# Third layer of a graph network: one 128-row tile of 64 fetched row by row by SyncE and ScalarE

## Chip, core and metric

One core of a Trainium2 chip runs one program. The metric is the time in microseconds from the launch to the end on that core; lower is better. The engines are TensorE (PE), VectorE (DVE), ScalarE (ACT), GpSimd (POOL) and SyncE (SP). POOL, ACT and SP can issue DMAs. A gather (an indirect DMA, whose row numbers lie in SBUF) is issued by POOL.

## What is computed

Four layers over a graph of 12500 nodes and 400000 edges sorted by destination, each behind a layer norm. The third, which the change touches, is

```python
h = x[row]                                   # row = src
h = jnp.concatenate([h, edge_attr], axis=1)  # 64 + 32
h = jax.nn.relu(h @ W1 + b1)                 # 128 wide, for each of the 400000 edges
h = h @ W2 + b2
agg = scatter_mean(h, col, x.shape[0])       # mean over the edges of a node
g = jax.nn.relu(jnp.concatenate([x, agg], axis=1) @ W3 + b3)
return g @ W4 + b4
```

The kernel first computes a table `r_table` of 12500 rows of 128 floats, x @ W1[:64] + b1 for each node (512 bytes a row). For an edge it needs the row of its source, plus edge_attr @ W1[64:].

## The kernel before

Edges are cut into 3125 tiles of 128. Four tiles are a slot (782 slots), 16 slots a cycle; the 64 tiles of a cycle give the change its name. In the third layer each slot n runs through these steps, on buffers that rotate by n % 4:

- SP loads the slot's edge attributes (`even_attributes`, L584) once `l2_pre` says that the product of slot n - 4 is done.
- POOL waits for the indices of the slot (`l2_idx`), then issues 4 gathers, one a tile, from `r_table` into `rows` (L735).
- PE multiplies the attributes (`pre2`, L2099, 8 matmul instructions) into PSUM and posts `l2_pre`. It may start slot n once slot n - 2 is joined.
- DVE joins (`join2`, L1555): it waits for the gathered rows and for `l2_pre`, adds the two, 128 x 512, and posts `l2_joined`.
- ACT applies relu (L902) and then casts the indices of slot n + 4 (L763), which lets POOL go on: it can be four slots ahead of DVE.
- PE sums the edges of slot n - 2 with one-hot matrices (`sum_even`, L2156), which needs its relu, its one-hot matrix and that DVE has added up slot n - 4.
- DVE adds the sums of slot n - 3 to the accumulator (`gather_even`, L1653) and builds the one-hot matrix for slot n + 1 (L1193). So in DVE's order the adding up of slot n - 3 stands behind the join of slot n.

Beside this, from slot 16 on, finished pairs of node blocks go through the rest of the layer (`node`), and from cycle 6 on PE already works on the fourth layer (`unit`, L2178, 14 matmuls in 14 of 16 slots), for which SP loads strips of an adjacency matrix, 448 KB each (L604). The order on each engine is written out by hand: `cycles` calls for each of 16 slots `slot`, `unit`, `node`, in loops over the cycles. There are 47 full cycles after the first (numbers 1 to 47), and 14 slots more.

SP's part of a slot is, word for word:

```python
if not isinstance(n, int) or n >= SLOTS:
    sp.wait_ge(S("l2_pre"), n + (1 - SLOTS))
...
if 0 <= n < UNITS:          # n = j - 2
    w, group, v = unit_of(g, i, n, part)
    sp.wait_ge(S("l3_unit"), w + 1)
```

## Time and profile before

| what | value |
|---|---|
| time, median of 3 runs | 13436.48 us (13432.38 to 13449.73) |
| the profiled execution | 13444.4 us, span 13442.6 us |
| third layer's loop (first to last gather) | about 8105 to 13298 us of the span |
| gathers in it (L735) | 3128, mean 951 ns each |
| joins in it (L1555) | 782 |
| instructions in all | 226040 |

A profile row names the line, engine, operation and tile of a group, its count, its busy time and mean length, and then the idle time of the engine just before it with what ended that wait. "remote" there means that the profile cannot tell whose event ended the wait. Starts in a timeline are microseconds from the start of the span. The ends of matmuls are modelled, those of other engines' instructions are not.

### The profile page before, as it was taken

Reading aid. Unit: us, or ns where it says so; the run is one execution under the profiler, and the core shown is the slowest. Engines: PE = TensorE matmul, PEld = TensorE weight load, DVE = VectorE, ACT = ScalarE, POOL = GpSimd, SP = SyncE. Lnnn points to the kernel's source line nnn. Section 1 sums busy time; section 2 is a strip of 40 time slices with the busy share of each in tenths; the row PEclk is TensorE's granted clock in tenths of the full one; section 3 lists DMA queues with packets and bytes.
Section 4 is the critical chain, followed back from the end, with each engine's and each line's share of the span. In section 5 each row is a group of like instructions: output and inputs, shape, how many; then the busy total and the mean of one; then the engine's idle time right before and its main releaser. Section 6 shows DMA issues by size and latency. Waiting matters only on the chain.

```text
span 13442.6 us, 226040 instructions
## 1 busy us (share of the span) xinstructions
PE 9367.3 (70%) x64328; PEld 7884.2 (59%) x64329; DVE 6376.4 (47%) x13543; ACT 2696.5 (20%) x6328; POOL 6327.5 (47%) x6640
## 2 busy tenths in 40 slices
PE   4555656655566656553999996677777777777777
PEld 3444444444444444443999995566666666666666
DVE  6555555555555555555112223344444444444445
ACT  1333333333333333331000001111111111111110
POOL 4555555555555555553000005655555555555553
PEclk5666666666666666666999995566666766766668
DMA  2333333333333333334999992233334333333336
GB/s 72 111 120 117 116 120 122 120 117 114 121 120 123 121 118 121 117 122 136 355 355 348 378 378 66 56 109 109 111 110 110 108 109 109 111 109 110 110 109 192
DMA packets 916676, 1942.30 MB, mean 144 GB/s; under 512 B 204802, under 2 KB 604640, under 8 KB 865762
## 3 DMA queue, kind: packets, MB, share of 16 engines
q1 hardware_dynamic: 676304, 1603.67, 34.4%
q0 software_dynamic: 213392, 325.18, 10.2%
q10 hardware_dynamic: 26626, 9.63, 0.3%
q8 instruction: 112, 1.84, 0.1%
q14 instruction: 242, 1.98, 0.0%
HBM read 1493.04 MB, written 444.79 MB: 144 GB/s over the span
## 4 chain that ended last, share of the span: by engine, by line
PE 44%; another core or an unknown queue 21%; issue 18%; DVE 11%; DVEq 3%; ACT 2%; DMA 1%; ACTq 0%; SPq 0%; POOL 0%; POOLq 0%
PE ps L2079 12%; PE ps L1952 5%; PE ps L1994 5%; PE ps L2156 4%; PE ps L2178 4%; PE ps L2099 4%; PE ps L1973 3%; DVE oh L1193 2%; PE ps L1965 2%; PE ps L1982 2%; DVE oh_hot L1314 2%; DVE l_part L1685 1%; DVE big L1653 1%; DVEq L1645 1%
## 5 line engine op out<-in xcount | busy, mean ns | idle before, releaser
L677 POOL DMA_INDIRECT rows<-q_table,idx x3232 | 3064.3, 948 | 2605.4 <-ACT idx L807 1686.4
L735 POOL DMA_INDIRECT rows<-r_table,idx x3128 | 2974.0, 951 | 2226.7 <-ACT idx L763 1295.7
L824 ACT CAST xh<-ps 128x784 f32 (+1 forms) x1616 | 1339.5, 829 | 3410.0 <-remote 1841.8
L2156 PE MATMUL ps<-act,oh 128*128 128x128 f32 x6256 | 1418.1, 385 | 809.6 <-issue 423.6
L1555 DVE TENSOR_TENSOR act<-ps,rows 128x512 f32<-128x512 f32 x782 | 539.3, 690 | 2806.4 <-remote 2288.5
L2079 PE MATMUL ps<-big,ring 128*128 128x195 bf16 (+1 forms) x19208 | 1703.3, 248 | 183.7 <-issue 67.9
L2079 PEld LDWEIGHTS ps<-big,ring 128*128 128x128 bf16 x19208 | 1660.4, 98 | 202.8 <-issue 86.9
L2156 PEld LDWEIGHTS ps<-act,oh 128*128 128x128 f32 x6256 | 1178.7, 275 | 993.9 <-issue 550.3
L2178 PE MATMUL ps<-big 128*128 (+1 forms) x8764 | 1271.2, 312 | 297.9 <-issue 269.6
L2099 PE MATMUL ps<-w_e,ea 32*128 32x128 f32 x6256 | 1295.0, 356 | 211.4 <-issue 195.5
L1314 DVE TENSOR_TENSOR oh_hot<-ps,codes 128x1568 bf16<-128x1568 f32 x809 | 1428.4, 1766 | 0.0
L902 ACT ACTIVATE act<-act 128x512 f32<-128x512 f32 x782 | 492.5, 630 | 4598.3 <-DVE act L1555 3890.7
L1982 PE MATMUL ps<-ident,big 128*128 128x128 f32 x1616 | 480.9, 396 | 1329.1 <-issue 1044.1
L2178 PEld LDWEIGHTS ps<-big 128*128 128x128 bf16 x8764 | 1053.2, 127 | 458.4 <-issue 393.7
L2099 PEld LDWEIGHTS ps<-w_e,ea 32*128 32x128 f32 x6256 | 1072.7, 249 | 418.7 <-issue 395.9
L1952 PE MATMUL ps<-big,ohT 128*128 x9708 | 1249.6, 225 | 35.0 <-issue 33.6
L1994 PE MATMUL ps<-oh_hot,oh_low 128*128 128x196 bf16 x6464 | 1170.6, 325 | 30.7 <-issue 26.9
L1952 PEld LDWEIGHTS ps<-big,ohT 128*128 128x128 bf16 x9708 | 975.3, 106 | 362.2 <-issue 75.7
L1314 DVE TENSOR_TENSOR oh_low<-ps,codes 128x1024 bf16<-128x1024 f32 x809 | 987.2, 1220 | 345.9 <-PE ps L1994 219.6
L1297 DVE TENSOR_TENSOR big<-ps,rows 128x256 f32<-128x256 f32 x808 | 339.9, 421 | 1680.6 <-remote 1619.4
L1965 PE MATMUL ps<-ident,big 128*128 128x128 f32 x1616 | 466.8, 386 | 947.9 <-ACT big L837 773.8
L1982 PEld LDWEIGHTS ps<-ident,big 128*128 128x128 f32 x1616 | 265.1, 205 | 1407.3 <-issue 1401.6
(309 smaller groups left out, 8110.6 us busy)
## 6 DMA issues: line engine op xcount, KB each, us to landing
ring<-adjacency SPq DMA_DIRECT2D x196, 1792.0 KB
big<-adjacency SPq DMA_DIRECT2D x626, 448.0 KB, 7.7
ring<-adjacency SPq DMA_DIRECT2D x196, 1344.0 KB
adjacency<-xh SPq DMA_DIRECT2D x202, 896.0 KB
adjacency<-xh SPq DMA_DIRECT2D x202, 672.0 KB
rel_row<-step_rel SPq DMA_DIRECT2D x405, 256.0 KB
scan_table<-big SPq DMA_DIRECT2D x404, 256.0 KB
rows<-q_table,idx POOLq DMA_INDIRECT x3232
```

The source lines that it names most:

```text
L677: nc.gpsimd.indirect_dma_start(out=rows0[:, s, k, :], out_offset=None, in_=q_table, in_offset=bass.IndirectOffsetOnAxis(idx[:, s, k:k + 1] ...
L735: nc.gpsimd.indirect_dma_start(out=rows[:, s, k, :], out_offset=None, in_=r_table, in_offset=bass.IndirectOffsetOnAxis(idx[:, s, k:k + 1], ...
L824: nc.scalar.copy(adj_out[:, bass.ds(b % 2, 1), :, at:at + HALF_G * GROUP].rearrange("p o h (g j) -> p g (o h) j", j=GROUP), built[:, :, 0: ...
L1314: return vec.tensor_tensor(one_hots[:, (s + 1) % 2, :, :], ps[:, 3, at:at + width].unsqueeze(1).to_broadcast([PART, SLOT_G, width]), codes ...
L1952: ins = mm(ps[:, 0, k * D:(k + 1) * D], L0E["ohT"][:, s % 2, k * PART:(k + 1) * PART], p_split[:, bass.ds(got[k], 1), piece, :].rearrange( ...
L1965: ins = nc.tensor.transpose(ps[:, 1, j * PART:(j + 1) * PART], L0E["joined"][:, s % 2, j * PART:(j + 1) * PART], ident[:, :])
L1982: ins = nc.tensor.transpose(ps[:, 1, PAIRS_E + j * PART:PAIRS_E + (j + 1) * PART], L0E["scan"][:, s % 2, j * PART:(j + 1) * PART], ident[: ...
L1994: ins = mm(ps[:, 4 + g // 2, at:at + HOT], ADJ["oh_low"][:, s % 2, g, :], ADJ["oh_hot"][:, s % 2, g, :], start=True, stop=True)
L2079: ins = mm(ps[:, k // 2, 0:3 * width], RING["adj"][:, k // 2, source, :], t[:, source, :, :].rearrange("p k f -> p (k f)"), start=source = ...
L2099: ins = mm(ps[:, s % 2, k * HID:(k + 1) * HID], L2E["ea"][:, s, k, :], w_e[:, :], start=True, stop=True)
L2156: ins = mm(ps[:, 4 + s % 2, 0:HID], L2E["oh"][:, s, k, :], L2E["act"][:, s, k, :], start=k == 0, stop=k == SLOT - 1)
L2178: ins = mm(ps[:, 2 + k, o * 3 * D:(o + 1) * 3 * D], strip[:, o, h, :], NODE["pieces"][:, bass.ds(group * SRC_G + h, 1), :].rearrange("p o ...
```

## The change

In cycles 1 to 47 the last tile of the last slot (slot 15 of the cycle, tile 63) is no longer gathered by POOL, whose slot 15 then has 3 gathers. Instead its 128 rows of `r_table` are fetched by 128 DMAs of one row (512 bytes) each into a buffer of their own. SP and ACT each load a list of 64 row numbers from HBM into SBUF, load 4 or 5 at a time into registers, and issue one DMA for each. In ACT's program the rows 64 to 127 stand in slots 1 to 13 of the same cycle (5 in a slot, 4 in the last), each batch behind the slot's relu, index cast and node work. In SP's program rows 0 to 47 stand in slots 5 to 15 of the cycle, and rows 48 to 63 in slots 0 to 3 of the next one, each batch behind that slot's attribute load and strip load. DVE's join of slot 15 waits for all 128 rows too, and is made of two instructions (128 x 128 from the new buffer, 128 x 384 from the gathered rows). The new buffers lie in words of two existing tiles that were unused at this time.

```diff
+FETCH_J = CYCLE - 1
+FETCH_TILE = FETCH_J * SLOT + SLOT - 1
+FETCH_SP = 64
+FETCH_ACT = PART - FETCH_SP
+SP_FROM, ACT_FROM = 5, 1
+SP_ROWS = (4, 4, 4, 4, 0) + (5, 5, 5, 5, 4, 4, 4, 4, 4, 4, 4)
+ACT_ROWS = (0, 5, 5, 5, 5, 5, 5, 5, 5, 5, 5, 5, 5, 4, 0, 0)
...
+                    "fetch_sp": ("grains_loaded", 16), "fetch_act": ("steps_turned", 16), "fetched": ("steps_stored", 32)}
...
+        maps = sb("maps", [PART, 2 * STEP_COLS], I16)
+        block_row, tile_row = maps[0:1, 0:STEP_COLS], maps[:, STEP_COLS:]
...
+        fetch_at = EVEN_COLS // SLOT + 2 * PART
+        fetch_ids = maps[0:1, EVEN_COLS // SLOT:fetch_at].bitcast(I32)
+        fetched = maps[:, fetch_at:fetch_at + 2 * HID].bitcast(F32)
...
+        def fetch_list(eng, c, first, count, name):
+            eng.dma_start(fetch_ids[:, first:first + count], A["tile_table"][bass.ds(c * (CYCLE * SLOT) + FETCH_TILE, 1), first:first + count]
+                          ).then_inc(S(name), 16)
+
+        def fetch_rows(eng, first, count):
+            _, nodes = nc.values_load_multi_w_load_instructions(
+                fetch_ids[:, first:first + count], engines=[eng.engine], min_val=0, max_val=NODES - 1,
+                skip_runtime_bounds_check_because="a source of an edge is a node")
+            for k in range(count):
+                eng.dma_start(fetched[first + k:first + k + 1, :], r_table[bass.ds(nodes[k], 1), :]).then_inc(S("fetched"), 16)
...
+                after(1, j)
...
+                def fetch(c, j):
+                    if j < SP_FROM - 1:
+                        if not isinstance(c, int) or c > 1:
+                            fetch_rows(sp, FETCH_SP + sum(SP_ROWS[:j]) - sum(SP_ROWS[:SP_FROM]), SP_ROWS[j])
+                    elif not isinstance(c, int) or c < CYCLES:
+                        if j == SP_FROM - 1:
+                            fetch_list(sp, c, 0, FETCH_SP, "fetch_sp")
+                        else:
+                            if j == SP_FROM:
+                                sp.wait_ge(S("fetch_sp"), earlier("fetch_sp") + c * 16)
+                                sp.wait_ge(S("l2_joined"), c * CYCLE)
+                                sp.sem_inc(S("pool_begun"), 1)
+                            fetch_rows(sp, sum(SP_ROWS[SP_FROM:j]), SP_ROWS[j])
+                cycles(sp, slot, lambda p, j: None, strip, ((0, edge), (edge, LOOPED)), fetch)
...
-            def even_gathers(i, s):
+            def even_gathers(i, s, count=SLOT):
...
-                for k in range(SLOT):
+                for k in range(count):
...
-                with pool.Fori(0, EVEN // SLOTS) as i:
+                with pool.Fori(0, CYCLE // SLOTS) as i:
                     for s in range(SLOTS):
                         even_gathers(i, s)
-                for s in range(EVEN % SLOTS):
-                    even_gathers(EVEN // SLOTS, s)
+                with pool.Fori(1, CYCLES) as c:
+                    for j in range(CYCLE):
+                        even_gathers(c * (CYCLE // SLOTS) + j // SLOTS, j % SLOTS, SLOT - 1 if j == FETCH_J else SLOT)
+                for j in range(LEFT):
+                    even_gathers(CYCLES * (CYCLE // SLOTS) + j // SLOTS, j % SLOTS)
...
+                def fetch(c, j):
+                    if isinstance(c, int) and c == CYCLES:
+                        return
+                    if j == 0:
+                        fetch_list(nc.scalar, c, FETCH_SP, FETCH_ACT, "fetch_act")
+                    if j == ACT_FROM:
+                        act.wait_ge(S("fetch_act"), earlier("fetch_act") + c * 16)
+                        act.sem_inc(S("pool_begun"), 1)
+                    if ACT_ROWS[j]:
+                        fetch_rows(nc.scalar, FETCH_SP + sum(ACT_ROWS[:j]), ACT_ROWS[j])
+                cycles(act, slot, node, lambda g, i, j, part, first: None, after=fetch)
...
+                def join_even(c, j):
+                    n, s = c * CYCLE + j, j % SLOTS
+                    here = isinstance(c, int) and c == CYCLES or j != FETCH_J
+                    count = 16 * SLOT * (j // SLOTS + 1)
+                    if s != FETCH_J % SLOTS:
+                        dve.wait_ge(S(f"l2_rows{s}"), c * (16 * CYCLE) + count)
+                    else:
+                        dve.wait_ge(S(f"l2_rows{s}"), c * (16 * CYCLE - 16) + (count + (16 if here else 0)))
+                    dve.wait_ge(S("l2_pre"), n + 1)
+                    if not here:
+                        dve.wait_ge(S("fetched"), earlier("fetched") + c * (16 * PART))
+                        vec.tensor_tensor(L2E["act"][:, s, SLOT - 1, :], ps[:, s % 2, (SLOT - 1) * HID:], fetched, ALU.add)
+                    some = SLOT if here else SLOT - 1
+                    vec.tensor_tensor(L2E["act"][:, s, 0:some, :].rearrange("p k f -> p (k f)"), ps[:, s % 2, 0:some * HID],
+                                      rows[:, s, 0:some, :].rearrange("p k f -> p (k f)"), ALU.add).then_inc(S("l2_joined"), 1)
...
-                        join2(c * CYCLE + j, s, i)
+                        join_even(c, j)
```

SP's queue, at the place where its program has passed into slot 3 of a cycle (`ea` the attributes of that slot, `big` the strip; `sum_sum` is the semaphore `l3_unit`). Before:

```order
L584 ISA [waits l2_pre]
L584 DMA ea<-edge_attr_T 32x4x128
L600 REGISTER_ALU
L604 ISA [waits sum_sum]
L604 DMA big<-adjacency 128x2x896
L584 ISA [waits l2_pre]
```

Now (`maps` is the tile that holds the row numbers and the fetched rows; these are the last 4 rows of the tile of the cycle before):

```order
L612 ISA [waits l2_pre]
L612 DMA ea<-edge_attr_T 32x4x128
L628 REGISTER_ALU
L632 ISA [waits sum_sum]
L632 DMA big<-adjacency 128x2x896
L365 TENSOR_LOAD maps
L369 ISA
L369 DMA maps<-r_table 1x128
L369 ISA
L369 DMA maps<-r_table 1x128
L369 ISA
L369 DMA maps<-r_table 1x128
```

A fourth pair of L369 follows. Between the strip load and the next slot's wait, nine instructions are new.

DVE's queue at the join of slot 15. Before:

```order
L1553 REGISTER_ALU [waits l2_rows3]
L1555 TENSOR_TENSOR act<-ps,rows 128x512 [waits l2_pre]
L1645 ISA
L1645 TENSOR_LOAD block_row
```

Now (`steps_stored` is the semaphore `fetched`):

```order
L1736 REGISTER_ALU [waits l2_rows3]
L1738 ISA [waits l2_pre]
L1739 TENSOR_TENSOR act<-ps,maps 128x128 [waits steps_stored]
L1741 TENSOR_TENSOR act<-ps,rows 128x384
L1701 ISA
```

The join has a third wait, and its first instruction reads the fetched rows.

## Rows read from the trace of the kernel before

**Rows 1.** The page: busy time, then 40 equal slices in tenths.

```profile
PE 9367.3 (70%) x64328; PEld 7884.2 (59%) x64329; DVE 6376.4 (47%) x13543; ACT 2696.5 (20%) x6328; POOL 6327.5 (47%) x6640
...
POOL 4555555555555555553000005655555555555553
```

**Rows 2.** Groups by line, 8714 to 13110 us: busy, mean ns, idle before, releasers.

```profile
L735 POOL DMA_INDIRECT rows<-r_table,idx x2626 | 2495.6, 950 | 1901.3 <-ACT idx L763 1126.3 <-issue 775.1
...
L1555 DVE TENSOR_TENSOR act<-ps,rows 128x512 f32<-128x512 f32 x656 | 452.6, 690 | 2307.5 <-remote 1877.6 <-PE ps L2099 247.1 <-issue 175.9
```

**Rows 3.** Timeline 8508 to 8532 us: start, length, instruction, idle before.

```profile
8511.14 0.94 POOL L735 DMA_INDIRECT rows<-r_table,idx  x1 [4.69 <-ACT idx L763]
...
8516.22 2.07 PE L2099 MATMUL ps<-w_e,ea 32*128 32x128 f32 x8
...
8524.99 0.95 POOL L735 DMA_INDIRECT rows<-r_table,idx  x1 [0.31 <-issue]
8528.34 0.69 DVE L1555 TENSOR_TENSOR act<-ps,rows 128x512 f32<-128x512 f32 x1 [10.93 <-remote]
...
8529.74 2.08 PE L2156 MATMUL ps<-act,oh 128*128 128x128 f32 x8 [7.44 <-DVE big L1653]
...
8530.58 0.94 POOL L735 DMA_INDIRECT rows<-r_table,idx  x1 [4.65 <-ACT idx L763]
```

**Rows 4.** Timeline 6600 to 6640 us, second layer, no gathers.

```profile
6599.82 2.84 PE L2079 MATMUL ps<-big,ring 128*128 128x195 bf16 x31
...
6602.70 0.36 DVE L1497 TENSOR_REDUCE rows<-ps 128x65 f32<-128x195 f32 x1 [8.79 <-PE ps L2079]
```

**Rows 5.** Timeline from 9795 us, DVE and SP at a slot 15.

```profile
9798.77 0.69 DVE L1555 TENSOR_TENSOR act<-ps,rows 128x512 f32<-128x512 f32 x1 [4.00 <-remote]
9798.92 0.32 SPq L584 DMA_DIRECT2D ea<-edge_attr_T  x1
9799.50 0.40 SPq L604 DMA_DIRECT2D big<-adjacency  x1
```

**Rows 6.** Timelines of SP's queue: DMAs that write one partition or one row.

```profile
35.50 0.25 SPq L448 DMA_DIRECT2D b_agg<-L_gnn_b  x1
...
44.62 0.25 SPq L454 DMA_DIRECT2D step_rows<-block_row  x1
45.97 0.40 SPq L456 DMA_DIRECT2D st_idx<-step_rows  x1
...
6164.56 0.78 SPq L539 DMA_DIRECT2D xh<-x  x1
```

**Rows 7.** Single lines: min/median/max ns, first and last start.

```profile
L345 SPq TENSOR_LOAD <-bad_row x1: 590/590/590, 6180.2 to 6180.2; - x1
...
L1645 DVEq TENSOR_LOAD <-block_row x782: 282/286/353, 8143.9 to 13318.3; - x196
...
L584 SPq FUSED_REGOPS  x748: 51/60/65, 8108.5 to 13200.7; - x187
L584 SPq MOVE ea<-edge_attr_T x748: 29/29/423, 8108.6 to 13200.8; - x187
...
L1716 DVE TENSOR_TENSOR xh<-xh,ps x33: 280/286/289, 9042.0 to 12472.2; 128x128 f32 x33
```

**Rows 8.** Timelines of DVE: the first and the last of 47 joins of a slot 15.

```profile
8319.15 0.69 DVE L1555 TENSOR_TENSOR act<-ps,rows 128x512 f32<-128x512 f32 x1 [5.67 <-remote]
...
13221.49 0.69 DVE L1555 TENSOR_TENSOR act<-ps,rows 128x512 f32<-128x512 f32 x1
13222.14 0.35 DVE L1653 SCALAR_TENSOR_TENSOR big<-ps,tile_row,big 128x128 f32 x1
```

**Rows 9.** Groups of ACT by line, 8714 to 13110 us.

```profile
L902 ACT ACTIVATE act<-act 128x512 f32<-128x512 f32 x655 | 412.5, 630 | 3878.2 <-DVE act L1555 3316.8 <-issue 561.4
```

**Rows 10.** Stretch: length; busy of PE, PEld, DVE, ACT, POOL; clock; DMA; GB/s.

```profile
8714.00:13110.00 4396.00, 3358.64 (x19033) 2869.94 (x19032) 1925.10 (x6389) 512.83 (x1474) 2494.75 (x2626) 0.68 0.39 110
```

**Rows 11.** Waits of SP's queue, 9000 to 12500 us: total, times, longest.

```profile
SPq L604 <- remote: 1330.0, 188, 13.2
SPq L584 <- remote: 688.2, 136, 14.4
```

More of the change, by code:

```diff
@@ L131, in gnn_kernel @@
         FINISHED = {"tail_normed": ("group_rows", GROUP_BATCHES), "tail_top": ("map_done", MAP_BATCHES), "tail_rest": ("map_rel", 2), "tail_mid": ("map_src", 2),
-                    "z_top": ("q_staged", CHUNKS), "z_mid": ("group_done", GROUP_BATCHES), "z_rest": ("l0_h", CHUNKS)}
+                    "z_top": ("q_staged", CHUNKS), "z_mid": ("group_done", GROUP_BATCHES), "z_rest": ("l0_h", CHUNKS),
+                    "fetch_sp": ("grains_loaded", 16), "fetch_act": ("steps_turned", 16), "fetched": ("steps_stored", 32)}
         def S(name):
@@ L167, in gnn_kernel @@
         rel_st = sb("rel_st", [PART, STEP_COLS], I16)
-        block_row = sb("block_row", [1, STEP_COLS], I16)
-        tile_row = sb("tile_row", [PART, STEP_COLS], I16)
+        maps = sb("maps", [PART, 2 * STEP_COLS], I16)
+        block_row, tile_row = maps[0:1, 0:STEP_COLS], maps[:, STEP_COLS:]
         last_row = sb("last_row", [PART, BLOCKS], I32)
@@ L357, in node_at, with cycles @@
                 node(c - 2, j + LAG)
-        def cycles(eng, slot, node, unit, spans=((0, LOOPED),)):
+        def cycles(eng, slot, node, unit, spans=((0, LOOPED),), after=lambda c, j: None):
             for j in range(CYCLE):
@@ L368, in cycles @@
                     node_at(node, c, j)
+                    after(c, j)
             for first, last in spans:
@@ L375, in cycles @@
                             node_at(node, g * SPAN + i + DENSE_FROM, j)
+                            after(g * SPAN + i + DENSE_FROM, j)
                     for j in range(CYCLE):
@@ L379, in cycles @@
                         node_at(node, g * SPAN + (SPAN // 2 + DENSE_FROM), j)
+                        after(g * SPAN + (SPAN // 2 + DENSE_FROM), j)
                     with eng.Fori(SPAN // 2 + 1, SPAN) as i:
@@ L384, in cycles @@
                             node_at(node, g * SPAN + i + DENSE_FROM, j)
+                            after(g * SPAN + i + DENSE_FROM, j)
             for j in range(CYCLE):
@@ L388, in cycles @@
                 node_at(node, CYCLES, j)
+                after(CYCLES, j)
         def unit_of(g, i, n, part):
@@ L607, in _ @@
                 edge = FIRST_B[1] // SPAN_BLOCKS
-                cycles(sp, slot, lambda p, j: None, strip, ((0, edge), (edge, LOOPED)))
+                def fetch(c, j):
[12 more added lines that the diff above has]
+                cycles(sp, slot, lambda p, j: None, strip, ((0, edge), (edge, LOOPED)), fetch)
                 sp.wait_ge(S("l2_added"), 2 * EVEN)
@@ L962, in node @@
                                              scale=1.0 / D).then_inc(S("l3_deviation"), 1)
-                cycles(act, slot, node, lambda g, i, j, part, first: None)
+                def fetch(c, j):
[9 more added lines that the diff above has]
+                cycles(act, slot, node, lambda g, i, j, part, first: None, after=fetch)
                 for t in range(TAIL_STATIC):
```

## The prediction

> **What bounds the kernel now.** I read the page first, then the groups by line of the third layer, then a timeline, and last the rows of the engines that the change loads.
>
> On the page no engine is full in the third layer: POOL shows 5 or 6 tenths in it [rows 1]. The groups by line say where to look. In 4396 us there are 656 joins, one per 6.70 us. POOL needs 4 x 0.95 us of work and 4 x 0.30 us of issue for a slot, 5.0 us, and stands 1126 us waiting for ACT's indices; DVE stands 2308 us before its joins, 1878 of them with a releaser that the profile can't name [rows 2]. The join waits for two things, the gathered rows and `l2_pre`. It isn't the rows: at 8530.58 POOL starts a gather after 4.65 us of waiting for indices, which are cast only after the join at 8528.34, and they are those of the slot four ahead. So when that join began, its own rows and those of three more slots had been issued, the oldest some 20 us before [rows 3].
>
> So it is `l2_pre`, and here is the odd thing. PE's last matmul of that slot starts inside the row at 8516.22 and ends at 8518.3, PE has nothing to do after 8522.3 (it waits 7.44 us for DVE), but the join starts only at 8528.34, ten microseconds after the product. In between, POOL issues gathers without a pause, from 8511.14 to 8525.94: 12 of them, three slots. The join comes 2.4 us after the last [rows 3]. Where no gathers run, in the second layer, a DVE instruction starts 0.04 us after the matmul it needs has ended (6602.66 and 6602.70) [rows 4]. I read this as: PE's posts are held back while POOL gathers in one go, and come out in its pause. The join then lets ACT cast the next indices, POOL restarts 2.24 us after the join (8528.34 to 8530.58), and the round begins again. A round of three slots is 12 gathers (15.0 us) and 4.6 us around them, 19.6 us. Thus a gather that is 14 us early and never waited for still costs its 0.95 + 0.30 = 1.25 us of POOL's time, because POOL's burst is what the join waits out.
>
> **What the change gives.** 47 gathers fewer at 1.25 us: 59 us, if each one ends a burst earlier. Bounds: 59 and, if the burst isn't the cause, 0. I take 59, by [rows 3, 4]. In the profile the gathers' transfers don't matter, so nothing else is won.
>
> **What it costs DVE.** Two instructions in place of one of 0.690 us. 128 x 128 out of PSUM takes 0.286 us [rows 7]; between that and the 0.690 us of 128 x 512, 128 x 384 is about 0.555 us (estimate, linear). Together 0.84, so 0.15 more, with a little issue 0.2 us. It counts where the join ends a wait, 19 of 47 times (below): 4 us.
>
> **What it costs ACT.** For a slot one load of registers and 5 DMAs. The load is 0.29 to 0.59 us [rows 7]. For an issue the nearest rows are SP's DMAs into one partition, 0.25 us, with 0.78 us as the far end [rows 6], and 0.09 us of register work ahead, as for L584 [rows 7]. I take 0.35 each, by the two equal rows of 0.25: 2.2 us a slot, behind the index cast, so that POOL doesn't wait for it. ACT waits 3878 of 4396 us before its relus [rows 9], 5.9 us a slot. The second of two close joins, some 3 to 4 us behind the first, may see its relu up to 1 us late, but POOL still has 5 us of the first slot's gathers then. I put it at nothing; at 0.78 us an issue it would be 4.8 us a slot, still under 5.9.
>
> **What it costs SP, and the join of slot 15.** In most slots nothing: SP waits 2018 us of 3500 in the two largest waits alone [rows 11], and loads attributes four slots ahead. The last four rows are another matter. They stand in slot 3 of the next cycle, behind SP's wait for `l2_pre` of four slots before. Four slots before slot 3 is slot 15. So SP can't issue them before PE has posted the product of slot 15, and that is the very event on which the join of slot 15 starts today. The join must be late by the whole of SP's way from there to the landing:
>
> - attribute load and strip load: at 9798.77 to 9799.90 (a slot 15), 1.13 us after the join's start [rows 5];
> - registers: between 0.29 and 0.59 us, 0.5 taken (SP's own row is the upper one) [rows 7];
> - three issues ahead of the last: 3 x 0.35 = 1.05 us;
> - last issue to landing: the DMA at 44.62 has landed when the next is issued at 45.97, 1.35 us [rows 6].
>
> In all 4.0 us; with the low ends (0.29 for the registers, 3 x 0.33 for the issues) 3.8, with the high ones (0.59, 3 x 0.87) 5.7.
>
> What it does to the round depends on which join slot 15's is. Of the 47, 19 begin 7.1 us or more after the join before: they end a wait, as the first one shown. The other 28 follow within 5.2 us, limited by DVE's own work, as the last one shown [rows 8]. A late first join moves the whole round: POOL is idle, and PE can't use the time, as its next sum waits for DVE's adding, which stands behind the join. 19 x 4.0 = 76 us. A late second join meets POOL in the first slot's gathers. SP first issues the rows of slot 2 (0.5 + 4 x 0.35 = 1.9 us) with its two loads (1.0), then the 4.0: the rows land 6.9 us after the first join, 3.1 us late. POOL gets the indices at 6.9 + 2.2 = 9.1 us, and runs dry at 2.2 + 5.0 = 7.2: a pause of 1.9 us. A pause is also what lets PE's posts out, so part of it is given back; between 0 and 1.9 I take 0.9. 28 x 0.9 = 25 us.
>
> **Sum.** -59 + 4 + 76 + 25 = +46 us on the profiled execution of 13444.4 us. It is 8 us over the median of the runs shown, which is inside their spread; on the median 13436.5 it makes 13482.5 us.
>
> **A rule of the Trainium skill.** One row here moved nothing large and landed in 1.35 us or less [rows 6]. The Trainium skill, page DMA: Bandwidth & Descriptors, section Rules for kernel authors, says that many small transfers should be made one large one, since small ones are mostly overhead, and its section on the anatomy of a DMA puts the fixed part at about 2.0 us (for a DMA from GpSimd). With 2.0 in place of 1.35 the first joins would cost 12 us more, an estimate from that page.
>
> **Rivals.**
>
> *PE is really at work (A).* The ends of matmuls are modelled. If PE was still busy until 8528, the burst isn't the cause, and the 59 us aren't won: +105 us, 13541.5. For it: the granted clock of the stretch is 0.68, a mean of 1.2 and 2.4 GHz, and PE is busy 3359 of 4396 us by its rows [rows 10]. Against it: the second layer's 0.04 us, and a join that keeps to the end of the burst. The Trainium skill, page Perfetto Trace Analysis, section Tensor Engine Instruction, says that the end is an estimate and that the post comes when PSUM has acknowledged; by it the ten microseconds may be work, which is this rival.
>
> *The wait is absorbed (B), faster.* While the join of slot 15 waits, POOL is idle and all held posts come out, which else takes up to 2.4 us after a burst [rows 3]. If the next round starts with this done, a first join costs 4.0 - 2.4 = 1.6 us and a second one nothing: 30 us against 59, so -25 us, 13411.5. It decides from the point where a first join costs less than (59 - 4 - 25) / 19 = 1.6 us.
>
> *Row DMAs are dear (C).* An issue costs 0.78 us: first joins 5.7 us, second ones 1.9: -59 + 4 + 108 + 53 = +106 us; with A as well +165, 13601.5.
>
> *It does nothing (D).* Credit and cost both vanish: the burst isn't the cause and the late join is hidden by slack in PE's own work. 13436.5.
>
> **How the numbers follow.** My forecast, with its bounds (first joins 3.8 to 5.7 us, second 0 to 1.9) from +17 to +107 us, has 0.52; A 0.15, B 0.17, C (over +80, A or not) 0.08, D 0.08. The range leaves out the far end of B and of C: 13410 to 13600. A difference under 0.2% (27 us) can't be told from none in this kernel. Faster by more: most of B, 0.14. Within: D, the low end of the forecast and the rest of B, 0.24. Slower by more: 0.62.
>
> **What would show it.** The join of slot 15 (its 128 x 128 instruction) should start 3.8 to 5.7 us after the start of SP's attribute load beside it, less 0.15, behind the landing of the last row; all other joins as before. POOL should have 3081 gathers, 47 fewer, and a slot's rate elsewhere of 6.7 us. Row issues on ACT and SP of 0.25 to 0.4 us, relus not later than before. I am wrong if the join of slot 15 isn't late (then the time falls by 50 us), if joins in the other slots move too, or if the rounds without a missing gather change.

## The result and the profile after

The changed kernel takes 13910.15 us, median of 8 runs (13874.72 to 13938.5), the kernel before beside it 13454.51 us, median of 8 (13432.38 to 13463.43). The ratio is 1.034, with a 95% interval of 1.0327 to 1.0353: some 456 us slower, where 46 were forecast. Slower was right, the size was not.

The profiled execution of the changed kernel spans 13915.0 us. From its page: busy time, the chain that ended last by engine and by line, and three groups (busy, mean ns, idle before with the releaser). SPq is SyncE's own queue of instructions, ACTq ScalarE's:

```profile
PE 9426.6 (68%) x64328; PEld 7964.1 (57%) x64329; DVE 6373.7 (46%) x13590; ACT 2696.7 (19%) x6328; POOL 6283.5 (45%) x6593
...
PE 38%; issue 24%; SPq 18%; another core or an unknown queue 11%; DVE 5%; ACT 2%; DMA 1%; DVEq 1%; ACTq 0%; POOL 0%; POOLq 0%
PE ps L2151 12%; SPq L369 10%; PE ps L2024 6%; PE ps L2066 6%; PE ps L2045 3%; SPq L612 3%; PE ps L2250 3%; SPq L365 2%; SPq L632 2%; PE ps L2054 2%; PE ps L2037 2%; PE ps L2228 2%; PE ps L2171 2%; DVE oh_hot L1370 1%
...
L777 POOL DMA_INDIRECT rows<-r_table,idx x3081 | 2929.2, 951 | 2743.6 <-ACT idx L808 1878.1
...
L1741 DVE TENSOR_TENSOR act<-ps,rows 128x512 f32<-128x512 f32 x766 | 521.4, 681 | 2701.0 <-remote 1995.9
L2250 PE MATMUL ps<-big 128*128 (+1 forms) x8764 | 1292.5, 318 | 675.6 <-DMA big<-adjacency 347.5
```

The engines do the same work as before [rows 1, 2]: the same matmuls, 47 gathers fewer, 47 DVE instructions more. What is new is SyncE's own queue in the chain, 18% of the span, more than half of it on L369, the row DMA. GpSimd waits longer for indices, and PE now waits for the strips that SyncE loads (L632). PE's own work isn't longer, though the granted clock of 8714 to 13110 us fell from 0.68 [rows 10] to 0.65: its matmuls take 82 us of a cycle in place of 81 (3077 of 4396 us busy, 3359 before).

The new instruction of the join of slot 15, by its line (count, ns, first and last start, and what it waited for):

```profile
L1739 DVE TENSOR_TENSOR act<-ps,maps x47: 290/292/293, 8324.1 to 13697.8; 128x128 f32<-128x128 f32 x47
...
  DMA maps<-r_table: 506.1, 47
```

All 47 joins of a slot 15 wait for the rows, 10.8 us each. From the first to the last of them there are 46 cycles of (13697.8 - 8324.1) / 46 = 116.8 us; before it was (13221.49 - 8319.15) / 46 = 106.6 us [rows 8]. 10.2 us a cycle and 46 cycles are 470 us, as much as the two profiled spans differ (13915.0 - 13442.6 = 472): the whole loss lies in the cycles with fetched rows.

SyncE's waits between 9000 and 12500 us (in total, times, longest), to be held against [rows 11]:

```profile
SPq L632 <- PE ps L2250: 214.2, 34, 11.8
SPq L632 <- remote: 181.4, 31, 11.9
SPq L612 <- PE ps L2171: 32.9, 14, 5.0
SPq L612 <- remote: 10.2, 4, 4.3
```

Two rows alone held 2018 us before, and all four hold 439 of 3500 us now. So SyncE hardly waits: the other 3061 us over 30 cycles are 102 of a cycle's 117 us, in which it works through its instructions. What it spends them on, the chain of waits between 9900 and 9940 us tells (start, length, whose step; "issue" is a step without a wait, here the register operations between the DMAs):

```profile
9903.50 0.70 issue
9904.19 0.73 SPq L369
9904.95 0.70 SPq L369
...
9907.83 0.71 issue
9908.54 0.72 SPq L369
9909.73 0.33 SPq L612
...
9934.43 1.67 DMA maps<-r_table
```

and beside it the timelines of SyncE's queue and of GpSimd:

```profile
9898.38 1.51 SPq L369 DMA_DIRECT2D maps<-r_table  x4
...
9903.48 6.05 SPq L369 DMA_DIRECT2D maps<-r_table  x4
...
9919.00 4.32 SPq L369 DMA_DIRECT2D maps<-r_table  x4
...
9924.59 1.50 SPq L369 DMA_DIRECT2D maps<-r_table  x4
```

```profile
9899.17 0.94 POOL L777 DMA_INDIRECT rows<-r_table,idx  x1 [4.50 <-ACT idx L808]
...
9906.66 0.95 POOL L777 DMA_INDIRECT rows<-r_table,idx  x1 [0.30 <-issue]
9911.87 0.95 POOL L777 DMA_INDIRECT rows<-r_table,idx  x1 [4.26 <-ACT idx L808]
...
9920.69 0.94 POOL L777 DMA_INDIRECT rows<-r_table,idx  x1 [0.30 <-issue]
9925.78 0.95 POOL L777 DMA_INDIRECT rows<-r_table,idx  x1 [4.15 <-ACT idx L808]
```

Four rows take 1.5 us, or 6.05 and 4.32 us, and the long ones lie inside and just behind GpSimd's runs of gathers (9899.17 to 9907.61, 9911.87 to 9921.63). In them nearly every step of SyncE's queue is 0.70 to 0.73 us, whether it is a DMA, a register operation or a register load. The slow steps don't begin with the run but 1 to 3 us into it, and end up to 2 us behind it. By line (min/median/max ns) the changed kernel has

```profile
L369 SPq MOVE maps<-r_table x3008: 2/29/1424, 8221.7 to 13696.0; - x188
L369 SPq DMA_DIRECT2D maps<-r_table x3008: 2/228/1436, 8221.8 to 13696.1; - x188
...
L612 SPq MOVE ea<-edge_attr_T x748: 2/29/797, 8105.5 to 13673.2; - x187
```

The medians are what was forecast, 228 ns for a DMA. The maxima aren't: even the old move of L612 reaches 797 ns, where 423 were seen before [rows 7].

### The profile page after: what moved, and what is told of

Read it like the earlier page. It is cut to its first block, busy times and chain, and to the rows that moved or that the text cites. A ratio compares the mean times of both kernels' runs of the same rounds, so it can differ in the third digit from the quotient of the medians.

```text
span 13915.0 us, 245708 instructions
## 1 busy us (share of the span) xinstructions
PE 9426.6 (68%) x64328; PEld 7964.1 (57%) x64329; DVE 6373.7 (46%) x13590; ACT 2696.7 (19%) x6328; POOL 6283.5 (45%) x6593
## 4 chain that ended last, share of the span: by engine, by line
PE 38%; issue 24%; SPq 18%; another core or an unknown queue 11%; DVE 5%; ACT 2%; DMA 1%; DVEq 1%; ACTq 0%; POOL 0%; POOLq 0%
PE ps L2151 12%; SPq L369 10%; PE ps L2024 6%; PE ps L2066 6%; PE ps L2045 3%; SPq L612 3%; PE ps L2250 3%; SPq L365 2%; SPq L632 2%; PE ps L2054 2%; PE ps L2037 2%; PE ps L2228 2%; PE ps L2171 2%; DVE oh_hot L1370 1%
## 5 line engine op out<-in xcount | busy, mean ns | idle before, releaser
L777 POOL DMA_INDIRECT rows<-r_table,idx x3081 | 2929.2, 951 | 2743.6 <-ACT idx L808 1878.1
L2228 PE MATMUL ps<-act,oh 128*128 128x128 f32 x6256 | 1377.9, 385 | 847.0 <-DVE big L1709 647.3
L2171 PE MATMUL ps<-w_e,ea 32*128 32x128 f32 x6256 | 1336.2, 370 | 178.0 <-issue 171.1
L2171 PEld LDWEIGHTS ps<-w_e,ea 32*128 32x128 f32 x6256 | 1127.3, 263 | 393.5 <-issue 377.5
L2024 PE MATMUL ps<-big,ohT 128*128 x9708 | 1245.3, 226 | 29.0 <-issue 27.9
```

What stands on the lines that cost most here:

```text
L777: nc.gpsimd.indirect_dma_start(out=rows[:, s, k, :], out_offset=None, in_=r_table, in_offset=bass.IndirectOffsetOnAxis(idx[:, s, k:k + 1], ...
L2024: ins = mm(ps[:, 0, k * D:(k + 1) * D], L0E["ohT"][:, s % 2, k * PART:(k + 1) * PART], p_split[:, bass.ds(got[k], 1), piece, :].rearrange( ...
L2171: ins = mm(ps[:, s % 2, k * HID:(k + 1) * HID], L2E["ea"][:, s, k, :], w_e[:, :], start=True, stop=True)
L2228: ins = mm(ps[:, 4 + s % 2, 0:HID], L2E["oh"][:, s, k, :], L2E["act"][:, s, k, :], start=k == 0, stop=k == SLOT - 1)
```

## Experiments

Ratios are to the kernel before, timed beside each experiment on the same chip. It took 13201.5, 13423.6, 13445.2 and 13209.8 us on the four chips used, so ratios are compared, not times. Theory **T**: while GpSimd gathers, other engines' instruction streams are slowed, and SyncE, with three instructions a row (two register operations for the address and the DMA), can't keep up. Rivals: the place of the last 16 rows (**S**), a dear row DMA (**C**), no credit for the gather (**A**).

### No rows at all

```
-                 cycles(sp, ..., fetch)
+                 cycles(sp, ...)
-                 cycles(act, ..., after=fetch)
+                 cycles(act, ...)
-     dve.wait_ge(S("fetched"), ...)
-     vec.tensor_tensor(..., fetched, ALU.add)
+     vec.tensor_tensor(..., rows[:, s, SLOT - 1, :], ALU.add)
```

> Leaves out all row DMAs and their lists: GpSimd gathers three tiles in slot 15, and the join of slot 15, still in two adds, adds old rows to its last tile. It measures the credit alone, beside 9 us (47 x 0.2 us) for the second add. Theory T (GpSimd's gathers set the pace through their bursts, the credit of 47 x 1.25 us is there, and the whole loss of the change comes from fetching the rows): 13454 - 59 + 9 = 13400 us, between 13380 and 13420. Rival A (TensorE's own work is the bound, no credit): 13450 to 13470. A time above 13600 would say that the loss is in the shorter gather or the split join and not in the rows.

Measured: 13129.6 us, ratio 0.9945 (0.9929 to 0.9962). The credit is there, 72 us net where 50 were expected (interval 50 to 94). So the rows cost 1.034 - 0.9945, nearly 4%, and A, by which nothing would be won, falls. The old move of L612 is never slow here, by its line:

```profile
L612 SPq MOVE ea<-edge_attr_T x748: 29/29/38, 7939.5 to 12899.2; - x187
```

### Rows fetched, and nobody waits

The join adds old rows as above, without the wait for `fetched`; one wait stands at the end of the loop.

```
+ if j == LATE_J and isinstance(c, int) and c == CYCLES:
+     dve.wait_ge(S("fetched"), ...)
```

> All 128 rows are fetched as in the change, but nothing waits for them until the end of the loop, and the join of slot 15 adds old rows to its last tile. If the loss is the wait of the join for the rows alone (10.8 us in each of 47 joins, on record as 4.0): 13400 to 13440 us. Theory T (SyncE's instructions are slowed while GpSimd gathers, so that SyncE falls behind with all it issues, attributes and strips too): part of the loss stays, 13450 to 13700 us. If SyncE's lateness alone sets the pace, the time stays at 13850 or more.

Measured: 13383.5 us, 1.014 (1.0123 to 1.0157). That is 1.95% over no rows: half of the rows' cost is there without any wait of the join for them. SyncE is late with all else too: PE's sum over the strips waited 373.3 us for them in the stretch of 9000 to 12500 us, where it was 22.4 us in the kernel before.

### SyncE's rows earlier

```
- SP_ROWS = (4, 4, 4, 4, 0) + (5, 5, 5, 5, 4, 4, 4, 4, 4, 4, 4)
+ SP_ROWS = (0, 0, 0, 0, 0) + (6, 6, 6, 6, 6, 6, 6, 6, 6, 5, 5)
```

> All of SyncE's 64 rows stand in slots 5 to 15 of the same cycle (6 or 5 a slot in place of 5 or 4), none behind the wait for the product of slot 15; the number of instructions is the same. Theory S (the loss is the place of the last 16 rows): the time falls to 13400 to 13450 us, below the kernel before. Theory T (SyncE has more than it can issue in a cycle): SyncE stays late, and 13550 to 13800 us are left, with strips and attributes as the releasers in place of rows.

Measured: 13507.6 us, 1.0242 (1.0224 to 1.0259): S is worth 1%, some 130 us, and the rest stays, as T expected. The join of slot 15 hardly waits for rows any more, but PE waits for strips (waits of both lines, 9000 to 12500 us for PE, the whole run for L1739):

```profile
  DMA maps<-r_table: 27.1, 4
```

```profile
PE ps L2250 <- DMA big<-adjacency: 615.7, 164, 9.4
```

### Fixed addresses

```
- eng.dma_start(fetched[...], r_table[bass.ds(nodes[k], 1), :])
+ eng.dma_start(fetched[...], r_table[first + k:first + k + 1, :])
```

> The row DMAs read fixed rows (0 to 127) in place of the tile's sources; the register loads stay, but no register enters an address, so that a row costs one instruction and not three. Theory T (every instruction of SyncE and ScalarE is slowed alike, at about 0.7 us, while GpSimd gathers): two thirds of the rows' issue go, the join's wait for the rows falls from 10.8 to about 4 us, and the time is 13450 to 13600 us. Rival (it is the DMA instruction itself, or the transfers, that is dear): 13800 us or more.

Measured: 13260.65 us, 1.0051 (1.0034 to 1.0067). The same 6016 row DMAs, but no register work; the register loads are gone as well, other than expected. Of the 4% that the rows cost, 1.1 are left (1.0051 - 0.9945), as T expected (13450 to 13600 is 1.000 to 1.011 of the 13454 it was reckoned from). An issue now has a median of 252 ns on SyncE and 272 ns on ScalarE, so C, which put it at 0.78 us, falls.

### Two plain instructions more

To the run with fixed addresses, two semaphore increments ahead of each row DMA.

```
+ for _ in range(2):
+     eng.sem_inc(S("pool_begun"), 1)
```

> The row DMAs read fixed rows, as in the run with fixed addresses, and two plain semaphore increments stand ahead of each of them, so that a row is three instructions again, with no register load and no register in an address. Theory N (the number of instructions of SyncE and ScalarE is what costs, whatever they are): the ratio to the kernel before goes back to 1.02 to 1.04, and instructions of 0.7 us are seen in both engines. Rival R (it is the registers: the loads of the list and the addresses worked out from them): the ratio stays at 1.00 to 1.01.

Measured: 13713.7 us, 1.0227 (1.0202 to 1.0252). Increments with a median of 17 ns cost 1.8%, some 240 us. Single ones are as slow as single DMAs are, on both engines:

```profile
L370 ACTq EVENT_SEMAPHORE  x5405: 3/17/1416, 8196.7 to 13461.1; - x194
L370 SPq EVENT_SEMAPHORE  x5311: 2/17/1435, 8195.4 to 13476.5; - x197
```

So the number of instructions is the largest part, but not all. Of the 4% that the rows cost, 1.1 stay with fixed addresses and 1.8 come back with two plain instructions a row. The remaining 1.1 (1.034 - 1.0227) go with the register work beyond its mere count; a cycle has 28 register loads, with medians of 0.49 us on SyncE and 1.30 us on ScalarE.

### Increments alone

Three increments in place of each row's three instructions; no row DMA.

```
- eng.dma_start(fetched[...], ...).then_inc(S("fetched"), 16)
+ for _ in range(3):
+     eng.sem_inc(S("pool_begun"), 1)
```

> In place of each row's three instructions stand three plain semaphore increments; no row is fetched, nothing waits for rows, and the join of slot 15 adds old rows to its last tile. Theory N (instructions that no longer arrive in time, whatever they are): instructions of about 0.7 us are seen on SyncE and ScalarE without a single row DMA, and the ratio to the kernel before is 0.998 to 1.014, above the 0.9945 without rows. Rival (it takes the issue of DMAs): no slow instructions, 0.993 to 0.997.

Measured: 13503.2 us, 1.004 (1.0029 to 1.0052), 0.9% over no rows. No row is fetched, and SyncE's other instructions are slow again (L613 is the attribute load):

```profile
L370 SPq EVENT_SEMAPHORE  x8319: 1/17/1422, 8263.7 to 13327.7; - x199
...
L613 SPq MOVE ea<-edge_attr_T x748: 2/29/1415, 8139.8 to 13299.4; - x187
```

29 ns to 1415 here, 29 to 38 without the additions. No row DMA is needed for slow instructions. The loss is smaller, though: with DMAs and register work in place of the increments, and still no wait for the rows, it was 1.95% over no rows.

### One gather a slot, with rows and without

From the second cycle on GpSimd gathers one tile of four and leaves the other three out; the joins' counts follow. Of the two kernels one fetches no rows, as in the first experiment, the other all of them.

```
- even_gathers(..., SLOT - 1 if j == FETCH_J else SLOT)
+ even_gathers(..., 1)
```

> As the run with one gather a slot, but without row DMAs and their lists; the join of slot 15 adds old rows to its last tile. It is the base for that run. Theory of the prediction (the gathers' bursts hold back the products that the joins wait for): a cycle falls from 97.9 us (the run without rows) to 85 to 93 us. Rival A (TensorE's work is the bound): the cycle stays at 96 to 98 us.

> From the second cycle on GpSimd gathers one tile in each slot and leaves out the other three (the joins add old rows in their place); all 128 rows of the last tile are fetched and joined as in the change. To be read beside the same kernel without the rows. Theory T (SyncE's and ScalarE's instructions are slow only while GpSimd gathers): with bursts a quarter as long, the stretches in which an instruction takes about 0.7 us go, a group of five rows takes about 2 us throughout, and the rows cost at most 2 us a cycle, under 100 us in all. Rival C (a row is dear whatever GpSimd does): the rows cost as much as with four gathers, 250 us or more.

Measured, single runs without an interval: 11182.1 us without rows, 11709.5 with, where the kernel before took 13423.6. (The 97.9 us of the text on record counted the split join twice; by the line of its 128x128 instruction that cycle has (12928.9 - 8148.6) / 46 = 103.9 us.) Without rows a cycle now takes (11002.9 - 8254.7) / 46 = 59.7 us, far under the 85 to 93 expected. PE can do a slot in 3.7 us, DVE too. Part of the fall is PE's clock: in 9000 to 10950 us it is granted 0.93 here and 0.70 in the run without rows and with all gathers, and PE's matmuls take 57 us of a cycle in place of 79. So at most half of the 44 us can be clock. The timeline shows when the joins start now:

```profile
10003.46 1.15 PE L2170 MATMUL ps<-w_e,ea 32*128 32x128 f32 x8
...
10004.65 0.69 DVE L1740 TENSOR_TENSOR act<-ps,rows 128x512 f32<-128x512 f32 x1 [1.22 <-PE ps L2170]
...
10006.78 1.15 PE L2170 MATMUL ps<-w_e,ea 32*128 32x128 f32 x8
...
10006.89 0.94 POOL L777 DMA_INDIRECT rows<-r_table,idx  x1 [3.89 <-ACT idx L808]
...
10008.93 0.68 DVE L1740 TENSOR_TENSOR act<-ps,rows 128x512 f32<-128x512 f32 x1
```

With GpSimd idle a join starts 0.04 us after its product (10004.61 to 10004.65). With one gather over it, it starts 1.0 us after (10007.93 to 10008.93), though there DVE had no idle time before it, so that this second one bounds the delay only from above.

With rows, four of them take 1.5 to 1.85 us throughout:

```profile
10003.89 1.81 SPq L369 DMA_DIRECT2D maps<-r_table  x4
...
10017.68 1.52 SPq L369 DMA_DIRECT2D maps<-r_table  x4
```

So much T had right: with short runs of gathers there is hardly a slow instruction. But the rows cost 527 us here, not under 100; by that number it was the rival's case (250 us or more). The cycle is 71.2 us ((11528.6 - 8254.7) / 46) and SyncE waits 302 of 2000 us in it, so it works 60 us of each cycle, against 22 without rows: 39 us for 64 rows, 0.6 us each. With a slot of 3.7 us even that fills SyncE for much of the cycle, and the last rows, behind the product of slot 15, hold its join by 6.5 us (307.8 us for 47, by its line). The expectation overlooked S. So a row costs SyncE about 0.6 us even without slow instructions.

### Gathers of 16 bytes a row

```
- out=rows[:, s, k, :], ..., in_=r_table,
+ out=rows[:, s, k, 0:4], ..., in_=r_table.rearrange("n (k f) -> (n k) f", f=4),
```

> The change, but each of GpSimd's gathers brings 16 bytes a row (4 words of the table read as narrow rows) in place of 512, with the same number of rows; the joins add what lies in the buffers. GpSimd's instructions should stay at about 950 ns. Theory G (what slows the other engines' instructions is GpSimd at work on a gather, whatever it moves): instructions of 0.7 us on SyncE and ScalarE stay, and the ratio to the kernel before stays at 1.02 to 1.04. Rival B (it is the gathered bytes in the DMA engines): the slow instructions go, and the ratio is below 1.00.

A gather brings 16 bytes a row, from the table read as narrow rows; the other 496 are left out.

Measured: 13901.65 us, 1.034 (1.0319 to 1.0361), where the changed kernel has 1.034. 1/32 of the bytes changes nothing that can be seen; a gather still takes its 951 ns:

```profile
L777 POOL DMA_INDIRECT rows<-r_table,idx x3081 | 2930.4, 951 | 2729.3 <-ACT idx L808 1855.2 <-issue 866.3 <-ACTq L983 7.9
```

So the bytes that a gather moves aren't what slows the others. The number of its rows, and with it of its transfers, was the same, so this run doesn't tell GpSimd's own work from them.

### ScalarE's half alone, and SyncE's

First: GpSimd gathers rows 0 to 63 of the tile (`last` is 64 in slot 15), ScalarE fetches the others, the join is three adds. Second: SyncE's rows only, ScalarE's are left out.

```
+ out=rows[0:last if k == SLOT - 1 else PART, s, k, :], ...
- cycles(sp, ..., fetch)
+ cycles(sp, ...)
```

```
- cycles(act, ..., after=fetch)
+ cycles(act, ...)
- dve.wait_ge(S("fetched"), earlier("fetched") + c * (16 * PART))
+ dve.wait_ge(S("fetched"), earlier("fetched") + c * (16 * FETCH_SP))
```

> GpSimd gathers rows 0 to 63 of the last tile of slot 15, ScalarE fetches rows 64 to 127 as in the change, and SyncE fetches none; the join of slot 15 is three adds. Nothing is left out. Theory T (SyncE's share is what runs late; ScalarE has time for its own): no wait for rows in the join, and the ratio to the kernel before is 0.995 to 1.010, the credit of the gather being at most half of 0.0055 and more adds costing 0.2 us each. If ScalarE's rows cost as much as SyncE's, since they hold up the casts of the indices that GpSimd waits for: 1.015 or more.

> SyncE's 64 rows as in the change, waited for in the join of slot 15; ScalarE fetches none, and the join adds old rows to its last tile. ScalarE's 64 rows alone, with 128 gathers of a full cost, came to 1.0107. If the shares add (1.034 for both, 0.9945 for none): SyncE's share alone gives 1.034 - (1.0107 - 0.9945 - 0.005) = 1.02 to 1.025, with a join of slot 15 of 13 to 15 us. If SyncE's part is late because both fetch at once: below 1.015.

Measured: 13561.8 us, 1.0107 (1.0084 to 1.0131), and 13478.85 us, 1.0206 (1.0189 to 1.0223). A gather of 64 rows takes 0.91 us where one of 128 takes 0.95, so the first has almost no credit. Against no rows ScalarE's half costs 1.0107 - 0.9945 = 1.6%; some 57 us of that, 0.4%, are the 47 gathers kept, and 13 us the third add of 0.28 us: 1.1% for the rows. SyncE's half costs 2.6%. -0.55 + 1.1 + 2.6 = 3.2%, nearly the 3.4 of the change. ScalarE's was forecast at nothing. Its rows aren't late: the join waited 2.5 us for them in all. But the indices that ScalarE casts behind them are: GpSimd's idle time before its gathers that a cast ended is 1462 us, 1296 in the kernel before. SyncE's rows alone hold the join by 9.8 us (448.8 us for 46), less than the 13 to 15 expected.

### Fixed addresses and earlier rows

Both edits from above.

> Fixed rows (one instruction a row, no register loads) and SyncE's rows in slots 5 to 15 of the same cycle, the two edits that so far brought 1.0242 and 1.0051 alone. If the change's loss is these two things, the number of instructions and the place of the last 16 rows, and nothing of the DMAs themselves: 0.994 to 1.000, next to the 0.9945 of the run without rows. If each DMA costs by itself: 1.003 or more.

Measured: 13492.1 us, 1.0036 (1.0026 to 1.0046), above the 0.994 to 1.000 expected, and where the expectation put a cost of each DMA by itself. Fewer instructions and an earlier place take the loss from 3.4 to 0.4%, but 0.9% over no rows stays. It is as much as three increments a row cost, so one DMA a row weighs more than one increment; what of it is the issue and what the transfer, no run separates.

### A wait on GpSimd

The kernel before, whole, with one wait more from the second cycle on (and the same one slot closer, with s in place of s - 1):

```
  pool.wait_ge(S("l2_idx"), i * SLOTS + (s + 1))
+ pool.wait_ge(S("l2_pre"), i * SLOTS + (s - 1))
```

> The computation of the kernel before, whole (four gathers, no rows fetched), with one more wait on GpSimd ahead of each slot's gathers from the second cycle on: until TensorE has posted the first product of two slots before. It puts a pause where a product is due. If the posts come out in GpSimd's pauses and long bursts are what a slot pays for: ratio 0.97 to 0.995. If the gathers' total is the bound and pauses only delay it: 1.00 to 1.03.

> The computation of the kernel before, whole, with GpSimd's extra wait one slot closer: until TensorE has posted the first product of the slot before. If a pause that ends with the post is what helps, whichever product it is: 0.96 to 0.98, next to the 0.9725 of the wait for two slots before. If pauses now come where GpSimd would have had work, so that its gathers end later than the products: 0.98 to 1.03.

Measured: 13082.3 us, 0.9725 (0.9705 to 0.9745), and 12893.0 us, 0.9764 (0.9747 to 0.978). The first is 363 us faster than the kernel before and the best version found. Its timeline (the waits of GpSimd have become regular, 2.7 us; they read "issue" there), and its groups of 8714 to 13110 us beside [rows 2]:

```profile
10001.48 0.94 POOL L779 DMA_INDIRECT rows<-r_table,idx  x1 [2.69 <-issue]
...
10010.40 0.94 POOL L779 DMA_INDIRECT rows<-r_table,idx  x1 [0.30 <-issue]
10014.08 0.94 POOL L779 DMA_INDIRECT rows<-r_table,idx  x1 [2.73 <-issue]
```

```profile
L779 POOL DMA_INDIRECT rows<-r_table,idx x2719 | 2577.7, 948 | 1656.8 <-issue 1544.2 <-remote 47.0 <-PE ps L2173 38.2
...
L1743 DVE TENSOR_TENSOR act<-ps,rows 128x512 f32<-128x512 f32 x681 | 470.0, 690 | 2029.5 <-remote 1717.3 <-issue 165.1 <-PE ps L2173 138.9
```

Of 254 runs of gathers that begin between 9000 and 12000 us, 209 are of 8 gathers, two slots; before, 147 of 247 were, and 31 were longer (11 or 12). The mean run isn't shorter (7.3 gathers before, 7.6 with the wait): the runs have become even. GpSimd's idle time fell from 1901 to 1657 us although a wait was added. With the wait one slot closer the joins begin to wait for gathers (1279 us in the same stretch, releaser `rows<-r_table,idx`), and a little of the gain is lost.

### The change with that wait

As it is, and with SyncE's rows earlier.

> The change as it is, with GpSimd's wait for the first product of two slots before. Theory T (the rows are late because SyncE's and ScalarE's instructions are slow while GpSimd gathers, and the wait changes only where the pauses lie): both effects add, 1.034 x 0.9725 = 1.006, from 1.000 to 1.015. If shorter stretches of gathering let SyncE catch up: 0.97 to 0.995. If the late rows of slot 15 now hold GpSimd too, through the products behind that join: 1.02 or more.

> The change with SyncE's rows in slots 5 to 15 of the same cycle and with GpSimd's wait for the first product of two slots before; nothing is left out. If both effects add: 1.0242 x 0.9725 = 0.996, from 0.985 to 1.005; it would be a form of the change that is faster than the kernel before, and slower than the wait alone (0.9725).

Measured: 13440.4 us, 1.0174 (1.0157 to 1.0191), and 13456.3 us, 1.0189 (1.017 to 1.0208). The effects don't add: 1.006 and 0.996 were expected. With the wait the change costs 4.6% over the same kernel without it, more than the 3.4 alone. The late rows now stop GpSimd too: in 9000 to 12500 us of the first run it waits 311 us for products (L2173), up to 14.3 us at a time, against 30 us, at most 2.9 at a time, without the rows. In the second run PE waits for strips. Waits of 9000 to 12500 us, the first of DVE in the one, the second of PE in the other:

```profile
DVE act L1741 <- DMA maps<-r_table: 495.0, 31, 19.6
```

```profile
PE ps L2252 <- DMA big<-adjacency: 576.0, 241, 9.5
```

No form of the change tried beats the kernel before; only leaving the rows out does.

## Why the prediction was wrong in size

- **The bound** (`l2_pre` held back by GpSimd's run of gathers): right in the main. Three gathers of four less bring a cycle to 59.7 us; one wait that only evens out the runs gives 2.75%. But it isn't as strict as told. The round of 12 gathers was a minority, 31 of 247. Of 260 joins that waited over 2 us between 9000 and 12000 us, 72 began while a run of gathers went on; the others began 1.8 us (median) behind its last one. In the very run of [rows 3] the first join had its product at once, 8512.21 + 2.07 to 8514.32, with GpSimd at its third gather:

```profile
8512.21 2.07 PE L2099 MATMUL ps<-w_e,ea 32*128 32x128 f32 x8
...
8514.32 0.69 DVE L1555 TENSOR_TENSOR act<-ps,rows 128x512 f32<-128x512 f32 x1 [0.41 <-PE ps L2099]
```

The Trainium skill, page Perfetto Trace Analysis, section Tensor Engine Instruction, calls a matmul's end an estimate; by that the ten microseconds could have been work. The run with one gather a slot speaks against it: there a join follows its product in 0.04 us, and PE does a slot in 3.7 us.

- **The credit**, 59 us less 4 for DVE: 55 forecast, 72 measured (50 to 94). Right. DVE's second add, 0.29 + 0.55 us, as estimated.
- **The last 16 rows** behind the product of slot 15: forecast 76 + 25 = 101 us. Moving them gave back 1.034 - 1.0242 = 1.0%, 130 us. Right in kind; that the size is near is luck. The landing took 1.67 us in the case shown, not 1.35, and each of the 47 joins waits 10.8 us, not 19 of them 4.0 and the others next to nothing.
- **The step that failed** is the sentence "In most slots nothing", with the 0.35 us a row under it. The 0.35 us came from two DMAs at 35 and 45 us, beside which no gather runs. The third one of the same rows, the 0.78 us at 6164.56 [rows 6], lies in a run of GpSimd's gathers that begins at 6154.26, and was taken as a far end without a look at what ran beside it. And the idle time of SyncE, 2018 of 3500 us, was taken as room without adding up what goes in. SyncE's work per cycle rose from 27.9 us (no rows: 2559 of 3500 us waiting, at 103.9 a cycle) to 102: 74 us for 64 rows and for what SyncE's older instructions lost beside them, 1.16 us a row in place of 0.35 and a share of a load. With one gather a slot it is 0.6. Everything that SyncE issues then came late, strips and attributes too, so that joins of all slots moved, which the prediction named as a sign of being wrong. From the start of one join to the next, slot 15's comes 14.7 us behind the one before it (mean of 46 cycles) and the other 15 take 102.2 us of a cycle; without rows these are 8.0 and 95.9 us. So 6.7 us a cycle were lost at slot 15 and 6.2 us at the others. The far end of 0.78 us (rival C) was too low as well, and for another reason than it gave: the DMA's own median is 0.228 us.
- **ScalarE**, put "at nothing": its half costs some 1.1%, 150 us. The traces show later index casts, not a wait for its rows.
- **The rivals.** A and D fell by the run without rows. B fell with the result: 10.8 us a join aren't absorbed. The range, to 13600, left out the true case, because no case had instructions that are slow by themselves, though the trace of before held the sign: posts of PE were seen held back, and that was taken for a matter of PE alone.

The Trainium skill, page Perfetto Trace Analysis, section DMA Optimizations, says that balancing DMAs over SyncE, ScalarE and GpSimd may help where descriptor generation is the limit. This change moves DMAs that way, with GpSimd busy for 5 to 6 tenths [rows 1]. The measurement speaks against it here: 47 gathers off GpSimd are worth 0.55%, their 6016 single rows on the two others cost 4%. Its page DMA: Bandwidth & Descriptors, section Rules for kernel authors, has the rule to make many small transfers one large one. The runs agree, but most of the price was paid in the instructions around them: with fixed addresses the same transfers cost 1.1 of the 4%.

**What stays open.** Why instructions are slow while GpSimd gathers. The traces show single instructions at 0.70 to 0.73 us on SyncE and ScalarE. They show them in and just behind runs of gathers, not at a run's start and hardly beside single gathers. A dense stream seems to be needed too (with fixed addresses no row DMA of ScalarE took over 453 ns), and the gathered bytes don't matter. That TensorE's late posts have the same cause is likely and not shown. The instruction queue of the profile carried more in the same stretch, 8714 to 13110 us, of the changed kernel and then of the kernel without rows:

```profile
q14 instruction: 335, 2.74, 0.2%
```

```profile
q14 instruction: 205, 1.68, 0.1%
```

That more packets go through this queue fits a supply of instructions that the gathers hold up, but no run separated this from other things that engines share. The same holds for the wait on GpSimd: that even runs of gathers are faster is measured, not how.

## What to carry to other kernels

Before work goes to an engine that looks idle, add up its instructions per cycle, register operations and loads included, at the price they have in that very stretch beside what runs there; here a price from a quiet stretch was three times too low (0.35 to 1.16 us). Where rows of the same kind differ twofold, look at what ran beside the dear one. An address from a register makes a row three instructions. Where an engine with long uninterrupted runs holds others back, try a wait on the very product that is due, before taking work off it: here the wait gave five times the credit of the 47 gathers (2.75% to 0.55%).

## What the hardware showed unexpectedly

- In and just behind GpSimd's runs of indirect DMAs, many instructions of SyncE and ScalarE take 0.70 to 0.73 us, single ones up to 1.44, if there are many of them: moves (median 29 ns), increments (17 ns), DMA issues (228 ns).
- A gather takes GpSimd 951 ns with 16 bytes a row as with 512, and 0.91 us with 64 rows in place of 128.
- A load of registers from SBUF takes ScalarE longer than SyncE, with one gather a slot too (medians of 1297 and 495 ns there). In the changed kernel, by line (min/median/max ns):

```profile
L365 SPq TENSOR_LOAD <-maps x705: 2/493/1342, 8220.8 to 13694.1; - x177
L365 ACTq TENSOR_LOAD <-maps x611: 16/1296/1408, 8221.2 to 13677.5; - x153
```

- With three gathers of four and the rows gone, TensorE is busy in 95% of 9000 to 10950 us, and its granted clock there is 0.93, mostly 2.4 GHz. In the changed kernel it is busy in 71% of them, and the clock is 0.64, a mix of 1.2 and 2.4 GHz.
